# Two attention layers: probs x v in two groups of four chunks, finishing a head later, and the row of maxima sent ahead of the stacks

## The diff under test

In each head, probs x v is issued after chunks 3 and 7 in groups of four chunks, instead of after chunks 1, 3, 5 and 7 in groups of two. Inverting, multiplying and splitting a head's output moves later for all heads but those at an iteration's border; the row of maxima is transposed into the other accumulator, with a wait of its own for head_done. The projections are cut into thirds (two matmuls of six to a chunk, say), and the norm's steps move later with them. SP sends the next row of maxima before the stacks, and regroups a head one head later.

```diff
-AV_AT = {1: (-2, -1), 3: (0, 1), 5: (2, 3), 7: (4, 5)}
-LEFT = 2
-FIRST_TRANSPOSE_AT = 5
-DEN_AT, TRANSPOSE_AT, EVAC_MAX_AT, INVERT_AT, NORMALIZE_AT = 3, 2, (2, 1), [(4, 0), (5, 0)], (5, 1)
-HIGH_OUT_AT, LOW_OUT_AT = (6, 0), (6, 1)
+AV_AT = {3: (-1, 0, 1, 2), 7: (3, 4, 5, 6)}
+LEFT = 1
+SCORE_FIRST = (0, 4)
+FIRST_TRANSPOSE_AT = 4
+DEN_AT, TRANSPOSE_AT, EVAC_MAX_AT = 3, 2, (2, 1)
+
+
+FINISH_SOON = {"invert": [(0, (4, 0)), (0, (5, 0))], "product": [(0, (5, 1))], "high": [(0, (6, 0))], "low": [(0, (6, 1))]}
+FINISH_LATER = {"invert": [(0, (7, 1)), (0, (7, 1))], "product": [(1, (0, 1))], "high": [(1, (1, 0))], "low": [(1, (1, 1))]}
...
-    0: ((3, 6), (4, 0), (4, 1, 0), (4, 1, 1)),
-    1: ((4, 2), (4, 2), (4, 3, 0), (4, 3, 1)),
...
+    0: (((4, 0), (4, 1), (4, 2)), (4, 3, 0), (4, 3, 1)),
+    1: (((4, 4), (4, 5), (4, 6)), (4, 7, 0), (4, 7, 1)),
...
-VARIANCE_AT, VAR_AT = (2, 5), (2, 6, 0)
-ROOT_BEFORE = (2, 5)
+VARIANCE_AT, VAR_AT = (3, 1), (3, 1, 1)
+ROOT_BEFORE = (3, 1)
...
-            return acc[h % 2][0:CHUNKS, TQ:TQ + P]
+            return acc[(h + 1) % 2][0:CHUNKS, TQ:TQ + P]
...
                 for h in range(HEADS):
+                    if h + 1 < HEADS:
+                        shift(i, h + 1)
+                    elif not last:
+                        shift(i + 1, 0)
                     if h + 3 < HEADS:
                         load(i, h + 3)
                     elif not last:
                         load(i + 1, h + 3 - HEADS)
-                    if h + 1 < HEADS:
-                        shift(i, h + 1)
-                    elif not last:
-                        shift(i + 1, 0)
...
+                if m >= 3:
+                    pe.wait_ge(head_done, m - 2)
                 nc.tensor.transpose(max_bank(i, h), neg_max[:, h % 2, :], idn[:, :]).then_inc(max_tr, 1)
...
-                            if c % 2 == 0:
+                            if c in SCORE_FIRST:
                                 score(i, h, c, u)
```

More of the change, by code:

```diff
@@ L69 @@
 EARLY_AT = {
[10 rows of a table removed]
[10 rows of a table added]
 }
 LATE_AT = {
-    10: ((0, 0), (0, 0), (0, 1, 0), (0, 1, 1)),
-    11: ((0, 2), (0, 4), (0, 5, 0), (0, 5, 1)),
+    10: (((0, 0), (0, 1), (0, 2)), (0, 3, 0), (0, 3, 1)),
+    11: (((0, 4), (0, 5), (0, 6)), (0, 7, 0), (0, 7, 1)),
 }
 OUT_AT = {
[4 rows of a table removed]
-}
-STATS_AT = {0: (1, 3, 1), 1: (1, 5, 1), 2: (1, 7, 1), 3: (2, 1, 1)}
-AGGREGATE_AT, MEAN_AT, DEVIATION_AT, SECOND_AT = (2, 2, 0), (2, 3), (2, 4, 0), (2, 4, 0)
-VARIANCE_AT, VAR_AT = (2, 5), (2, 6, 0)
-ROOT_BEFORE = (2, 5)
[4 rows of a table added]
+}
+STATS_AT = {0: (1, 4, 0), 1: (2, 0, 0), 2: (2, 4, 0), 3: (2, 6, 1)}
+AGGREGATE_AT, MEAN_AT, DEVIATION_AT, SECOND_AT = (2, 7, 0), (3, 0), (3, 0, 1), (3, 0, 1)
+VARIANCE_AT, VAR_AT = (3, 1), (3, 1, 1)
+ROOT_BEFORE = (3, 1)
 NORMED = [(t, u) for u in range(HALVES) for t in range(CT)]
-NORMED_AT = [((3, 0, 0), (3, 1, 0)), ((3, 1, 1), (3, 2, 0)),
-             ((3, 3, 0), (3, 4, 0)), ((3, 5, 0), (3, 6, 0))]
-LOW_AFTER = [(3, 1), (3, 2), (3, 3), (3, 4)]
-AV_AT = {1: (-2, -1), 3: (0, 1), 5: (2, 3), 7: (4, 5)}
-LEFT = 2
-FIRST_TRANSPOSE_AT = 5
-DEN_AT, TRANSPOSE_AT, EVAC_MAX_AT, INVERT_AT, NORMALIZE_AT = 3, 2, (2, 1), [(4, 0), (5, 0)], (5, 1)
-HIGH_OUT_AT, LOW_OUT_AT = (6, 0), (6, 1)
+NORMED_AT = [((3, 3, 0), (3, 3, 1)), ((3, 4, 1), (3, 5, 1)),
+             ((3, 6, 1), (3, 7, 0)), ((3, 7, 1), (4, 0, 1))]
+LOW_AFTER = [(3, 4), (3, 4), (4, 1), (4, 1)]
+AV_AT = {3: (-1, 0, 1, 2), 7: (3, 4, 5, 6)}
[5 more added lines that the diff above has]
+FINISH_LATER = {"invert": [(0, (7, 1)), (0, (7, 1))], "product": [(1, (0, 1))], "high": [(1, (1, 0))], "low": [(1, (1, 1))]}
 WARM_UP = 9
@@ L137, in at_step, with finishing, shares @@
 def at_step(table, part, where):
-    return [k for k, steps in table.items() if steps[part] == where]
+    return [k for k, steps in table.items() if steps[part:part + 1] == (where,)]
+def finishing(what, first, last, h, where):
+    found = []
+    for back in (2, 1):
+        later, dens_in = back - 1, h - (back - 1)
+        if first and dens_in < 1:
+            continue
+        soon = dens_in == 0 or (last and dens_in == HEADS - 1)
+        found += [(back, n) for n, at in enumerate((FINISH_SOON if soon else FINISH_LATER)[what])
+                  if at == (later, where)]
+    return found
+def shares(table, where):
+    return [(k, n, len(steps[0])) for k, steps in table.items() for n, at in enumerate(steps[0]) if at == where]
 def attention_blocks(nc, x, w, bias, group_avg, ident, out):
@@ L290, in no_maxima, with head_before @@
             return i == ITERS - 1 and h >= HEADS - 2
+        def head_before(i, h, back):
+            return (i, h - back) if h >= back else (i - 1, HEADS + h - back)
         def half_tile(buffer, t, u, rows=slice(0, P)):
@@ L414, in body @@
                         if not first:
+                            regroup(i - 1, HEADS - 2)
                             regroup(i - 1, HEADS - 1)
[L416 to L421, removed]
+                    elif h >= 2:
+                        regroup(i, h - 2)
+                        if last and h == HEADS - 1:
+                            regroup(i, h - 1)
                     if last and h == 3:
@@ L603, in body @@
                                                  scale=SCALE).then_inc(exp_done, 1)
-                            for k in at_step(LATE_AT, 2, (h, c, u)):
+                            for k in at_step(LATE_AT, 1, (h, c, u)):
                                 evac(i, k, i // IMAGES, None)
                             if not last:
-                                for k in at_step(EARLY_AT, 2, (h, c, u)):
+                                for k in at_step(EARLY_AT, 1, (h, c, u)):
                                     evac(i + 1, k, (i + 1) // IMAGES, v_next)
@@ L612, in body @@
                                             normalize(i + 1, half, (i + 1) % IMAGES, a)
-                            if (c, u) == HIGH_OUT_AT and (h > 0 or not first):
-                                head_out_high(*((i, h - 1) if h > 0 else (i - 1, HEADS - 1)))
+                            for back, _ in finishing("high", first, last, h, (c, u)):
+                                head_out_high(*head_before(i, h, back))
                             if (c, u) == ((FIRST_TRANSPOSE_AT, 1) if first and h == 0 else EVAC_MAX_AT):
@@ L791, in body @@
                             if not first:
-                                for k in at_step(OUT_AT, 2, here):
+                                for k in at_step(OUT_AT, 1, here):
                                     residual(i - 1, k, k, (i - 1) // IMAGES, img)
@@ L804, in body @@
                                     norm_var(i + 1)
[L805 to L813, removed]
+                            for k in at_step(LATE_AT, 2, here):
                                 split(i, k, i // IMAGES)
                             if not last:
-                                for k in [k for k, steps in EARLY_AT.items() if steps[3:] == (here,)]:
+                                for k in at_step(EARLY_AT, 2, here):
                                     split(i + 1, k, (i + 1) // IMAGES)
+                            for back, a in finishing("invert", first, last, h, (c, u)):
+                                invert_half(*head_before(i, h, back), a)
+                            for back, _ in finishing("product", first, last, h, (c, u)):
+                                product(*head_before(i, h, back))
+                            for back, _ in finishing("low", first, last, h, (c, u)):
+                                head_out_low(*head_before(i, h, back))
             nc.vector.memset(ones[:, :], 1.0).then_inc(const_set, 1)
@@ L930, in times_values @@
                     wait(pe, head_done, n - 1)
+                    if not (n == 0):
+                        pe.wait_ge(max_evac, HEADS * ITERS if n == HEADS * ITERS - 1 else n + 2)
                 if h == 0 and c % 4 == 0:
@@ L955, in denominators, with products, share_of, project @@
                         mm.then_inc(den_mm, 1)
-            def products(where, w_parts, x_parts, start, stop, w_moves=False):
+            def products(where, w_parts, x_parts, first, at_end, share, w_moves=False):
                 pairs = [(w_parts[0], x_parts[0])] if len(w_parts) == 1 else [
                     (w_parts[a].bitcast(F32R), x_parts[b].bitcast(F32R)) for a, b in ((0, 0), (0, 1), (1, 0))]
+                mm = None
                 for n, (w_part, x_part) in enumerate(pairs):
-                    still, moving = (x_part, w_part) if w_moves else (w_part, x_part)
-                    mm = nc.tensor.matmul(where, still, moving, start=start and n == 0,
-                                          stop=stop and n == len(pairs) - 1)
-                return mm
-            def project(i, k, part, layer, prev, prologue=False):
+                    if n in share:
+                        still, moving = (x_part, w_part) if w_moves else (w_part, x_part)
```

(82 more changed lines are left out.)

## The program it belongs to

```
x = x + attention_0(group_norm(x))
x = x + attention_1(group_norm(x))

attention(x):
  q, k, v = W_qkv @ x + b                       # 256 -> 3 x 256 channels
  p   = softmax(q^T k / sqrt(32))               # per head, 1024 x 1024
  out = p @ v                                   # per head, 1024 x 32
  return W_proj @ out + b_proj
```

## Where the time went without the edit

| | before |
|---|---|
| median of 3 (us) | 589.9 (589.76 to 593.73) |
| profiled execution, its own time (us) | 589.39 |
| span of its profile (us) | 587.2 |
| TensorE matmuls busy | 547.6 us, 93% |
| GpSimd busy | 490.5 us, 84% |
| VectorE busy | 450.0 us, 77% |
| ScalarE busy | 346.8 us, 59% |
| probs x v: matmuls, mean of one | 2048, 387 ns |
| mean granted TensorE clock, of full speed | 0.991 |

### One profiled run, no edit

One profiled execution on the slowest core, in us unless ns is written; L12 is line 12 of the kernel. 1 busy time (PEld: TensorE's weight loads), 2 busy tenths in 40 slices (PEclk: granted clock), 3 DMA queues, 4 the chain that ended last, 5 costly groups with the idle time before them and its releaser, 6 DMA issues.

```text
span 587.2 us, 11214 instructions
## 1 busy us (share of the span) xinstructions
PE 547.6 (93%) x4146; PEld 339.0 (58%) x4146; DVE 450.0 (77%) x787; ACT 346.8 (59%) x666; POOL 490.5 (84%) x238
## 2 busy tenths in 40 slices
PE   3878989999999999999999999899999999999996
PEld 3755444566765564566665565466765656555454
DVE  4597797778778798778888888687778778887534
ACT  3514466766566545956665655675666555666681
POOL 3505788988999998989999999888999999979891
PEclk9998999999999999999999999899999999999999
DMA  8440221223333331333321333331223432333002
GB/s 295 102 96 18 56 55 45 58 64 72 74 72 108 82 71 32 72 75 72 75 67 60 95 69 73 72 73 46 49 58 104 109 72 56 90 96 68 20 20 90
DMA packets 23302, 43.74 MB, mean 74 GB/s; under 512 B 5840, under 2 KB 14288, under 8 KB 23248
## 3 DMA queue, kind: packets, MB, share of 16 engines
q1 hardware_dynamic: 23152, 42.76, 29.5%
q10 hardware_dynamic: 96, 0.26, 0.2%
HBM read 4.33 MB, written 2.10 MB: 11 GB/s over the span
## 4 chain that ended last, share of the span: by engine, by line
PE 69%; DVE 19%; ACT 4%; issue 3%; DMA 2%; POOL 2%; POOLq 0%; SPq 0%; DVEq 0%; ACTq 0%
PE score_t L892 18%; PE acc L935 18%; PE score_q L909 15%; PE misc L963 10%; DVE max_part L654 9%; DVE rden L674 5%; PE acc L952 4%; POOL psums L502 2%; ACT probs L602 2%; PE acc L963 1%; DMA probs<-in_w 1%; DVE xs L696 1%; DVE acc L682 1%; DVE qk L761 1%; DVE bn L702 1%
## 5 line engine op out<-in xcount | busy, mean ns | idle before, releaser
L654 DVE TENSOR_REDUCE max_part<-score_q 128x1 f32<-128x512 f32 x512 | 329.0, 678 | 102.4 <-PE score_q L909 101.7
L502 POOL TENSOR_TENSOR psums<-psums,probs 128x1024 f32<-128x1024 f32 x160 | 381.4, 2384 | 21.2
L602 ACT ACTIVATE probs<-score_t 128x512 f32<-128x512 f32 x496 | 280.6, 597 | 188.2 <-PE score_t L892 184.5
L909 PE MATMUL score_q<-k_stack,q_stack 96*128 96x512 f32 x512 | 204.7, 414 | 15.8 <-DVE max_part L654 13.7
L892 PE MATMUL score_t<-q_stack,k_stack 97*128 97x512 f32 x496 | 212.8, 432 | 4.7 <-ACT probs L602 3.6
L935 PE MATMUL acc<-probs,v_now 128*32 128x256 f32 x2048 | 138.1, 387 | 0.0
L892 PEld LDWEIGHTS score_t<-q_stack,k_stack 97*128 97x128 f32 x496 | 93.8, 190 | 76.2 <-issue 37.5
L909 PEld LDWEIGHTS score_q<-k_stack,q_stack 96*128 96x128 f32 x512 | 97.6, 191 | 52.1 <-DVE max_part L654 33.5
L502 POOL TENSOR_TENSOR psums<-probs 128x1024 f32<-128x1024 f32 x32 | 76.3, 2385 | 41.3 <-ACT probs L602 39.2
L935 PEld LDWEIGHTS acc<-probs,v_now 128*32 128x32 f32 x2048 | 53.9, 110 | 65.2 <-issue 36.7
L674 DVE RECIPROCAL rden<-acc 128x128 f32<-128x128 f32 x62 | 58.5, 946 | 11.6 <-PE acc L952 11.6
(11 more groups left out here) (130 smaller groups left out, 380.6 us busy)
## 6 DMA issues: line engine op xcount, KB each, us to landing
q_stack<-qk_hi SPq DMA_DIRECT2D x64, 128.0 KB, 2.3
k_stack<-qk_hi SPq DMA_DIRECT2D x62, 128.0 KB, 2.4
attn<-head_out SPq DMA_DIRECT2D x124, 64.0 KB, 2.0
q_stack<-qk SPq DMA_DIRECT2D x32, 128.0 KB, 2.4
k_stack<-qk SPq DMA_DIRECT2D x32, 128.0 KB, 2.4
v_now<-v_next SPq DMA_DIRECT2D x6, 512.0 KB, 3.1
xs<-in_x SPq DMA_DIRECT2D x4, 512.0 KB, 6.6
probs<-in_w SPq DMA_DIRECT2D x4, 512.0 KB, 6.8
```

The lines of the kernel that those rows point to most:

```text
L502: nc.gpsimd.tensor_tensor(total, probs[:, 0, :] if a == 1 else total, probs[:, a, :], ALU.add).then_inc(sum_done, 1)
L602: nc.scalar.activation(probs[:, c, HALF * u:HALF * u + HALF], score_bank(i, h, c, u)[:, :], ACT.Exp, scale=SCALE).then_inc(exp_done, 1)
L654: nc.vector.tensor_reduce(max_part[:, h % 2, k:k + 1], score_q[(UNITS * h + k) % MAXBANKS][:, :], AX_X, ALU.max, negate=True).then_inc(max ...
L909: nc.tensor.matmul(score_q[g % MAXBANKS][:, :], q_stack[0:PARTS, slot, P * c:P * c + P], k_stack[0:PARTS, slot, HALF * u:HALF * u + HALF], ...
```

## Expected

TensorE was taken to bound the kernel, GpSimd close behind. 21 us saved on TensorE, capped by GpSimd at 12 to 16, less a few for unevenness and a wait, gave minus 10 us: 580 us, range 571 to 592.

## On the chip

The edit cost 0.8% of the run time.

| | before | after |
|---|---|---|
| median (us), four runs each, in turn on one chip | 591.42 (589.76 to 593.73) | 596.76 (594.63 to 599.26) |
| ratio, 95% interval | | 1.008 (1.0042 to 1.0118) |
| profiled execution, its own time; its span (us) | 589.39; 587.2 | 594.63; 592.8 |
| mean granted TensorE clock, profiled execution | 0.991 | 0.971 |
| TensorE matmuls busy (us) | 547.6 | 551.6 |

The change made the kernel slower by 0.8%. The engines have the same work; the granted clock of TensorE is lower. In all four runs after, its mean was 0.963 to 0.971.

The account below looks back on a forecast made before the run.

Parts of the forecast that it names:

- Leaving the scores for probs x v and coming back costs 0.33 us, and 64 of 128 such interruptions go: 21 us of TensorE: On TensorE in 32 heads: four groups become two, saving 64 x 0.33 = 21 us, not all of it reaching the end.
- Projections are only spread thinner, beside scores of the same shape: On TensorE: no matmul is removed and the projections only sit thinner among the scores; no cost was given.
- The finishing of a head moves into the longer pauses of VectorE; the new wait for head_done eats a little: On VectorE: finishing fills pauses where scores would run out; with unevenness, the wait before the transposition eats a few us.
- GpSimd leaves 3 to 4 us an iteration: GpSimd idles some 4 us beyond its pace per 137.2 us iteration, so 12 to 16 us in four can be had.
- It ends slower if each longer pause starves VectorE by a reduction, 612 us: On VectorE: 64 pauses each losing a 0.68 us reduction, plus 43.5 minus 21, 612 us; chance of slower 0.16.
- The row of maxima ahead of the stacks removes at most 0.9 us: In SP's sending order: the earlier row of maxima removes at most the existing 0.9 us wait.

## Review

### Why the prediction was wrong

The prediction was 580 us and faster; the change measured 596.8 against 591.4 us, slower by 0.8%.

The main cause of the measured loss is TensorE's granted clock. The change makes TensorE stand still at new or longer waits, for a stack of keys at head 6 (2.1 us, three times) and for VectorE in the norm at head 3 (0.4 to 0.9 us, twice in a row), and behind five of these six places in the profiled execution the clock falls to 1.2 GHz for most of 4 to 8 us; its mean is 0.963 to 0.971 in the four runs. What shows it: with scores repeated inside those waits, 45 matmuls added and no wait taken away, the same kernel took 589.4 us at a mean clock of 0.988 to 0.994, 7.3 us less (0.4% faster than the kernel before on the same chip, where the change is 0.8% slower). That is more than the whole loss of 5.3 us. The waits by themselves are not it: all of TensorE's listed waits together rose from 34.9 to 36.3 us. The kernel before follows its clock too: of its runs beside that kernel, three with a mean of 0.991 took 588.4 to 589.0 us, and three with 0.977 to 0.978 took 593.1 to 595.0.

The Trainium skill has this kind of loss for waits on DMA: a matmul engine that waits between bursts of work is throttled again and begins the next burst cold (TensorE: Matmul & The Clock Gate, HAM oscillation). The trace agrees in part: behind two of the three waits of 2.08 us, scores or the matmuls of a projection came to stand nearly twice as far apart (scores 0.42 to 0.43 in place of 0.24 us), once after 1.4 us at the usual distance; behind the third the clock stayed up.

The clock explains the loss, but not the whole distance to the forecast: with the clock kept up the change still gained only about 1 us (589.4 against 590.6 beside it), not 10. The forecast's saving did not reach the end either.

Point by point:

- *Leaving the scores for probs x v and coming back costs 0.33 us, and 64 of 128 such interruptions go: 21 us of TensorE.* The price was right; a group of four shows 0.34 us. That the saving reaches the end, less what GpSimd takes, was not. With early keys and the late norm, groups of four and of two took 594.1 and 593.0 us; with the norm early, 605.4 and 585.3; with keys and norm both late, 596.8 and 605.5. So the groups of four were worth something only in the last pair, where the wait for the late keys was 2.1 us with them and 2.9 without. Nowhere else did the saving show.
- *Projections are only spread thinner, beside scores of the same shape.* This is the step that failed first, a cost put at nothing. I priced their matmuls and not their deadlines. One of them makes the last keys of the next iteration's head 0, whose scores begin two heads ahead, at head 6. Spread to chunk 6 of head 5, it let the keys land 2.1 us late in three iterations. With it early again the kernel took 594.1 us, 2.6 us less, and the loss against the kernel before on the same chip was 0.3% and not 0.8%.
- *The finishing of a head moves into the longer pauses of VectorE; the new wait for head_done eats a little.* That wait was small, 3.5 us in 14 pieces. But the norm also moved, to the start of head 3, where VectorE has it, the inverting and the reductions together, and TensorE waited 0.88 and 0.55 us in a row there. In groups of two with early keys, the late norm cost 7.7 us (593.0 against 585.3 us; 1.8% by their ratios to the kernel before).
- *GpSimd leaves 3 to 4 us an iteration.* Its pace was read rightly: from head 5 to head 2 it ran after the change without a wait of over 0.2 us in the iteration read. But the room was not taken. It lies at head 3 and ahead of head 4, and there the change made GpSimd wait longer, 2.68 and 2.97 us in one iteration. With the clock kept up these were 2.45 and 1.60 us, and the iteration took 137.2 us, as before the change: in six of the eight heads GpSimd adds without a pause, so that time saved on TensorE there cannot reach the end, and around the norm its waits remained.
- *It ends slower if each longer pause starves VectorE by a reduction, 612 us.* The sign came true by another way. VectorE's idle time in wait for scores rose by only 2 us in all, from 101.7 to 103.7.
- *The row of maxima ahead of the stacks removes at most 0.9 us.* With the order put back, the changed kernel took 601.0 us, so the order cost nothing. It may be worth some 4 us here (the intervals overlap), not by the old wait, but since late keys hold the row back as well: the wait at head 6 was then 2.7 us.

The clock stood in no term of the sum. The trace of before had shown that it can fall here: in one of the three heads with the norm, 8 us at a mean of 0.79.

What stays open: why the groups of four do so much worse with the norm at its old places (605.4 us) than at its late ones (594.1 us). The trace shows two groups of 32 in one head at 3.6 us each, at the lower clock, but a group of 3.64 us stands in the changed kernel too, the mean clocks are alike (0.968 to 0.971 against 0.971 to 0.976), and no run takes the lower clock away there by itself. Nor is it known why a wait of 2.08 us lowered the clock twice and once not. Nor was it measured which part of the change makes the fastest kernel, groups of two with keys and norm early, 585.3 us, 1.5% faster than the kernel before; it keeps the later finishing, the thirds of the other projections and the order of SP.

### What to carry to other kernels

When work is moved or spread on TensorE, price its deadline as well as its matmuls: who needs the result, through which DMA, and how long before. A wait of TensorE costs itself and often the clock behind it: here waits of 0.4 to 2.1 us at two places of an iteration brought falls that were worth 7.3 us in all. So look at the granted clock of each stretch before adding up. Ask also, stretch by stretch, which engine sets the pace: time saved on TensorE where GpSimd adds without a pause did not show in the end. Where a wait can't be removed, repeating a matmul that writes the same result again, ahead of its signal, may be cheaper than standing still.

### What the runs showed of the hardware that was not expected

- Adding 45 matmuls of 0.235 us took 7.3 us off the kernel, as the granted clock stayed at its upper level.
- Waits of 0.88 and 0.55 us within 2 us, with scores between them, stood ahead of a fall to 1.2 GHz that lasted over a group of probs x v (2.90 in place of 1.93 us); in the kernel with keys and norm early two whole groups ran at that level (3.64 and 3.62 us).
- The same wait of 2.08 us for the same stack lowered the clock behind it in two iterations and not in the third.
- The clock varies from run to run in one kernel: the kernel before had means of 0.977 to 0.991 in 13 runs, and times of 588.4 to 595.0 us along with them.
